# A two-layer decoder on one core: the six blocks between the first cross attention and the causal attention written as one block by quarters, and six of eight experts prepared during the second cross attention

**Profile.** How to read it: one execution, slowest core, us unless ns; L and a number is a source line. 1 busy time by engine, 2 the same in 40 slices (tenths; PEclk the granted TensorE clock), 3 DMA queues, 4 the chain that set the end, 5 groups by cost and what they waited for, 6 DMA issues and landing times. The chain is left out here.

```text
span 759.6 us, 14820 instructions
## 1 busy us (share of the span) xinstructions
PE 639.3 (84%) x5564; PEld 470.3 (62%) x5564; DVE 607.7 (80%) x1230; ACT 445.8 (59%) x714; POOL 327.6 (43%) x362
## 2 busy tenths in 40 slices
PE   2686989999999266789999869899999978698993
PEld 1475779999988133223333247799999875565663
DVE  4875799999993849898886156999999947899997
ACT  1626679788874014146667617788888735265551
POOL 2581716555587610121112310165555868165631
PEclk9869999999999559799999989999999996799997
DMA  7200000000000000000000000000000003011000
GB/s 245 72 1 2 1 1 2 3 1 2 1 2 1 0 1 0 0 1 1 1 1 1 1 1 1 1 2 2 2 2 2 1 4 104 9 29 56 28 0 28
DMA packets 9369, 11.64 MB, mean 15 GB/s; under 512 B 972, under 2 KB 7256, under 8 KB 9304
## 3 DMA queue, kind: packets, MB, share of 16 engines
q1 hardware_dynamic: 9160, 10.78, 4.7%
q10 hardware_dynamic: 144, 0.01, 0.0%
HBM read 10.26 MB, written 0.52 MB: 14 GB/s over the span
## 5 line engine op out<-in xcount | busy, mean ns | idle before, releaser
L841 ACT ACTIVATE BIG<-BIG,PBIAS 128x512 f32<-128x512 f32 x208 | 141.7, 708 | 28.3 <-DVE BIG L910 28.0
L870 DVE TENSOR_TENSOR RM<-PS,RM 128x512 f32<-128x512 f32 x192 | 128.1, 677 | 14.5 <-ACT BIG L849 10.9
L849 ACT ACTIVATE BIG<-PS 128x512 f32<-128x512 f32 x208 | 120.8, 582 | 23.1 <-PE PS L777 15.8
L910 DVE TENSOR_TENSOR BIG<-BIG,PS 128x512 f32<-128x512 f32 x200 | 131.0, 676 | 0.0
L761 POOL CAST BIG<-BIG 128x512 f16<-128x512 f32 x96 | 58.6, 611 | 137.0 <-ACT BIG L841 133.2
L763 POOL TENSOR_TENSOR BIG<-BIG 128x512 f16<-128x512 f32 x96 | 111.8, 1164 | 7.7
L775 PE MATMUL PS<-QH,CT 128*128 128x256 f16 (+1 forms) x408 | 112.0, 274 | 1.6 <-PEq L645 1.0
L776 PE MATMUL PS<-QL,CT 128*128 128x256 f16 (+1 forms) x408 | 112.0, 275 | 0.0
L777 PE MATMUL PS<-QH,CT 128*128 128x256 f16 (+1 forms) x408 | 111.9, 274 | 0.0
L805 PE MATMUL PS<-VN,BIG 128*128 128x129 f32 x832 | 111.9, 277 | 0.0
L1273 ACT ACTIVATE BIG<-PS 128x1024 f32<-128x1024 f32 (+3 forms) x96 | 73.3, 812 | 64.2 <-PE PS L1219 64.2
(11 more groups left out here) (233 smaller groups left out, 1217.7 us busy)
## 6 DMA issues: line engine op xcount, KB each, us to landing
BIG<-in_L_ffn_W SPq DMA_DIRECT2D x16, 256.0 KB, 3.1
VN<-in_ctx SPq DMA_DIRECT2D x1, 3200.0 KB
SQUARES<-in_squares SPq DMA_DIRECT2D x1, 960.0 KB, 5.3
ROWS_ALL<-in_rows SPq DMA_DIRECT2D x1, 576.0 KB, 6.4
X<-in_x SPq DMA_DIRECT2D x1, 512.0 KB, 4.4
SQUARES<-in_squares SPq DMA_DIRECT2D x1, 512.0 KB, 5.1
out<-X SPq DMA_DIRECT2D x2, 256.0 KB, 2.4
BF_ALL<-in_bf_squares SPq DMA_DIRECT2D x1, 96.0 KB, 5.1
```

What stands on the lines that cost most here:

```text
L841: act.activation(slot(b), slot(b), ACT.Exp, bias=PBIAS[0:rows_of(chunk(b)[1]), :]).then_inc(s_pr, 1)
L849: act.activation(slot(b), score_bank(b), ACT.Copy).then_inc(s_scc, 1)
L870: dve.tensor_tensor(r, score_bank(b), r, ALU.max).then_inc(s_ring, 1)
L910: dve.tensor_tensor(s2, s2, m.unsqueeze(1).broadcast_to([P, 2, QW]), ALU.subtract).then_inc(s_sub, 1)
```

**Timings so far.**

| what | value |
|---|---|
| time, median of 3 (lowest to highest) | 761.79 us (761.37 to 762.28) |
| the profiled execution: its time, and the span of its trace | 761.32 us, 759.6 us |
| busy in the span: PE, DVE, ACT, POOL | 639.3, 607.7, 445.8, 327.6 us |
| mean granted TensorE clock | 0.927 of full speed |
| first cross attention's last reciprocal on DVE | 243.2 us |
| first row maximum of the causal block on DVE | 304.9 us |
| second cross attention's last reciprocal on DVE | 622.7 us |
| first and last splitting of a hidden round on DVE (L1676) | 651.0 and 742.9 us |

**Task.**

```python
x = x + L0_attn(layernorm(x))                       # local attention over windows of 3
x = x + L0_xattn(ctx_1024, layernorm(x))            # cross attention, values @ Wv, + h, layer norm, gamma, beta
x = x + L0_ffn(layernorm(x))                        # real(ifft(fft(x) @ w)) + bias: one 128x128 matrix, MIX
x = x + L1_attn(layernorm(x))                       # causal attention, 16 heads of 8
x = x + L1_xattn(layernorm(x), ctx_1024)            # cross attention
x = x + L1_ffn(layernorm(x))                        # 8 experts, top 2, hidden 512, plus a shared expert
# in L1_ffn, for each e of 8 experts (all tokens go through all experts):
#   h = gelu(flat @ W1[e] + b1[e]);  out += combine[:, e] * (h @ W2[e] + b2[e])
```

**Modification.**

1. The six blocks between the first cross attention and the causal one become one block, whose work goes by quarters of 256 tokens in three norm stages. The value projection, the statistics and the centring of quarters 0 to 2 are issued inside the attention, at fixed steps of its loops after the last scores. Residuals are added by a further product with the identity into the same PSUM bank (the projected values and the mixing product), and norms are applied on ACT with a scale and a bias that POOL prepares. The 16 projections into head rows are issued between the quarters' other work. Clearing of the values' and half of the keys' buffers moves from POOL's memset to ACT, and the copies of keys into per-head places (`keys_apart`) are shared between DVE, which did all of them before, and POOL. Buffers in `BIG` move for this.
2. Experts 0 to 5 are loaded, scaled and split in the second cross attention, each into a place of its own: three at its start, three in pieces between POOL's other work. Experts 6 and 7 are split by POOL at the start of the last block. The step that makes the high part is a copy instead of a product with 1.0.
3. The three hardware loops over pairs of experts are written out, and the copy of the hidden biases goes away.

```diff
-        def attend(finish, meanwhile=None):
+        def attend(finish, meanwhile=None, loads=None, between=None, alongside=None):
...
             with nc.Block() as block:
+                if loads is not None:
+                    block.sync(loads)
...
                             pool.tensor_copy(high, slot(b)).then_inc(s_ph, 1)
                             pool.wait_ge(s_ph, m + 1)
                             pool.tensor_tensor(low, slot(b), high, ALU.subtract).then_inc(s_pl, 1)
+                        elif between is not None:
+                            between(pool, b)
...
                             score(t)
                         if t >= LAG:
                             values(t - LAG)
+                        if alongside is not None:
+                            alongside[0](pe, t)
...
                         if t < ALL:
                             keep(t)
+                        if alongside is not None:
+                            alongside[1](act, t)
 
...
                             shift(t - LAG + 4)
                         if t >= LAG + BLOCKS and (t - LAG) % BLOCKS == 0:
                             divide((t - LAG) // BLOCKS - 1)
+                        if alongside is not None:
+                            alongside[2](dve, t)
...
-        def value_stage(w_value, dst, add, meanwhile=None):
-
...
         QS = work16(0, GROUPS, TOKENS)
         KS = work16(2048, GROUPS, TOKENS)
-        KZ = work16(4096, HEADS, TOKENS)
-        VA = work(12288, TT, HEADS, STRIP)
+        KZ = work16(17920, HEADS, TOKENS)
+        VA = work(13824, TT, HEADS, STRIP)
         PBS = 4
-        PB = work(16384, PBS * HPG, HALF).rearrange("p (s i) q -> p s i q", i=HPG)
+        PB = work(4096, PBS * HPG, HALF).rearrange("p (s i) q -> p s i q", i=HPG)
         HEAD_ROWS = SQUARES[:, 1:9, :].rearrange("p (w g) d -> p w (g d)", w=2)
 
-        AT = [work(2048, TOKENS), work(3072, TOKENS), work(24576, TOKENS), OT[:, :]]
...
         def add_biases(pool):
 
             split_values(pool)
+            pool.wait_ge(s_vsplit, 4)
+            clear_keys(pool, 1)
             pool.tensor_tensor(XN[:, :, :], XN[:, :, :], over_tokens(R["L0_xattn_bv"]), ALU.add).then_inc(s_pb, 1)
             pool.tensor_tensor(X[:, :, :], X[:, :, :], over_tokens(R["L0_xattn_beta"]), ALU.add).then_inc(s_pb, 1)
             head_row_weights(pool)
...
-        attend(keep_out, add_biases)
-        value_stage(W["L0_xattn_Wv"], NAT, XN, meanwhile=ones_in_values)
-
-        norm_stage(NAT, NAT, 1e-5, turn=False, gain=R["L0_xattn_gamma"], pool_after=lambda pool: clear_keys(pool, 0))
-
-        norm_stage(X, XN, 1e-5, pool_after=lambda pool: clear_keys(pool, 1))
-        linear_stage(MIX[:, :], R["L0_ffn_bias"], False)
-
-        norm_stage(X, XN, 1e-5)
+        UNITS = [(g, side, h) for h in range(2) for g in range(GROUPS) for side in (1, 0)]
+        UNIT_BANK = (5, 6, 7, 5, 6, 7, 5, 6, 7, 3, 4, 5, 6, 7, 3, 4)
+        TURN_ORDER = [(1, 0), (1, 1), (1, 2), (1, 3), (2, 0), (2, 1), (2, 2), (3, 0), (2, 3), (3, 1), (3, 2), (3, 3)]
+        STATS_ORDER = [(1, 0), (1, 1), (1, 2), (2, 0), (1, 3), (2, 1), (2, 2), (3, 0), (2, 3), (3, 1), (3, 2), (3, 3)]
...
+        def turn(pe, stage, q):
+            src = ON if stage == 1 else XN
+            if stage > 1:
+                pe.wait_ge(s_ga, APPLY_ORDER.index((stage, q)) + 1)
+            else:
...
+        def project_out(pe, q):
+            pe.wait_ge(s_gk, TURN_ORDER.index((1, q)) + 1)
+            pe.wait_ge(s_pb, 1)
+            for t in of(q):
+                o = in_bank(gain_bank(q), q, t)
+                pe.matmul(o, XT[:, t * P:(t + 1) * P], W["L0_xattn_Wv"], start=True, stop=False)
+                mm = pe.matmul(o, ident[:, :], XN[:, t, :], start=False, stop=True)
+            mm.then_inc(s_gv, 1)
+
+        def statistics(dve, stage, q, eps):
+            m = STATS_ORDER.index((stage, q))
+            if stage == 2:
+                dve.wait_ge(s_gg, q + 1)
+            else:
+                dve.wait_ge(s_gv if stage == 1 else s_gl, q + 1)
+            for t in of(q):
+                src = (in_bank(gain_bank(q), q, t), X[:, t, :], in_bank(mix_bank(q), q, t))[stage - 1]
+                done = dve.bn_stats(ST[:, t, :], src)
+            done.then_inc(s_gst, 1)
+            dve.wait_ge(s_gst, m + 1)
+            for t in of(q):
+                done = dve.bn_aggr(MV[:, t, :], ST[:, t, :])
+            done.then_inc(s_gag, 1)
+            dve.wait_ge(s_gag, m + 1)
+            dve.tensor_scalar(VE[:, own_tiles(q)], MV[:, own_tiles(q), 1], eps, None, ALU.add).then_inc(s_gvar, 1)
+
+        def centre(dve, q):
+            for t in of(q):
+                done = dve.scalar_tensor_tensor(out=NAT[:, t, :], in0=in_bank(gain_bank(q), q, t),
+                                                scalar=MV[:, t, 0:1], in1=R["L0_xattn_gamma"],
+                                                op0=ALU.subtract, op1=ALU.mult)
+            done.then_inc(s_gc, 1)
+
+        def first_norm_pe(pe, t):
+            if t == 106:
+                pe.wait_ge(s_ring, ALL + QCHUNKS - 1)
+                turn(pe, 1, 0)
+            if t == 110:
+                turn(pe, 1, 1)
+            if t == 111:
+                project_out(pe, 0)
+            if t == 115:
+                project_out(pe, 1)
+            if t == 119:
+                turn(pe, 1, 2)
+            if t == 124:
+                pe.wait_ge(s_ring, ALL + QCHUNKS)
+                project_out(pe, 2)
+
+        def first_norm_act(act, t):
+            if t == 109:
+                keep_turned(act, 1, 0)
+            if t == 113:
+                keep_turned(act, 1, 1)
+            if t == 122:
+                keep_turned(act, 1, 2)
+            if t == ALL + LAG - 1:
+                act.wait_ge(s_pv, 2 * BLOCKS + 22)
+                act.activation(VA.rearrange("p t h s -> p (t h s)"), NOUGHT[:, 0:1].broadcast_to([P, TT * HEADS * STRIP]),
+                               ACT.Copy).then_inc(s_cv0, 1)
+                act.wait_ge(s_pv, 3 * BLOCKS + 4)
+                act.activation(KZ[:, 0:HEADS // 2, :].bitcast(F32).rearrange("p h t -> p (h t)"),
+                               NOUGHT[:, 0:1].broadcast_to([P, HEADS * TOKENS // 4]), ACT.Copy).then_inc(s_ck0, 1)
+
+        def first_norm_dve(dve, t):
+            if t == 117:
+                statistics(dve, 1, 0, 1e-5)
+                centre(dve, 0)
+            if t == 121:
+                statistics(dve, 1, 1, 1e-5)
+                centre(dve, 1)
+            if t == 130:
+                statistics(dve, 1, 2, 1e-5)
+                centre(dve, 2)
+
+        attend(keep_out, add_biases, alongside=(first_norm_pe, first_norm_act, first_norm_dve))
...
         with nc.Block() as block:
...
+                def mix(q):
+                    pe.wait_ge(s_gk, TURN_ORDER.index((2, q)) + 1)
+                    pe.wait_ge(s_gb, q + 1)
+                    if q >= 2:
+                        pe.wait_ge(s_gx, q - 1)
+                    else:
+                        pe.wait_ge(s_gc, 3 + q)
+                    for t in of(q):
+                        o = in_bank(mix_bank(q), q, t)
+                        pe.matmul(o, XT[:, t * P:(t + 1) * P], MIX[:, :], start=True, stop=False)
+                        mm = pe.matmul(o, ident[:, :], X[:, t, :], start=False, stop=True)
+                    mm.then_inc(s_gl, 1)
...
+                def rows(n):
+                    g, side, h = UNITS[n]
+                    before = [m for m in range(n) if UNIT_BANK[m] == UNIT_BANK[n]]
+                    if before:
+                        pe.wait_ge(s_cl, before[-1] + 1)
+                    pe.wait_ge(s_gk, TURN_ORDER.index((3, 2 * h + 1)) + 1)
+                    if UNIT_BANK[n] in (3, 4):
+                        pe.wait_ge(s_gx, QUARTERS)
                     pe.matmul(unit(n)[1], HEAD_ROWS[:, side, g * P:(g + 1) * P], XT[:, h * HALF:(h + 1) * HALF],
                               start=True, stop=True).then_inc(s_cp, 1)
-                for t in range(TT):
-                    pe.matmul(PS[:, 6 + t // HT, (t % HT) * P:(t % HT + 1) * P], XT[:, t * P:(t + 1) * P],
...
+                turn(pe, 1, 3)
+                project_out(pe, 3)
+                turn(pe, 2, 0)
+                mix(0)
+                turn(pe, 2, 1)
+                mix(1)
+                turn(pe, 2, 2)
+                turn(pe, 3, 0)
+                turn(pe, 2, 3)
+                turn(pe, 3, 1)
+                mix(2)
+                pe.wait_ge(s_cw, 6)
+                rows(0)
+                rows(1)
+                mix(3)
+                rows(2)
+                causal_values(0)
+                rows(3)
+                turn(pe, 3, 2)
+                rows(4)
+                turn(pe, 3, 3)
+                for n in range(5, len(UNITS)):
+                    rows(n)
+                causal_values(1)
 
...
+                def apply(stage, q):
+                    act.wait_ge(s_gnm, APPLY_ORDER.index((stage, q)) + 1)
```

(275 more changed lines are left out.)

124 lines of the change are left out of this document (53 added, 71 removed).

**Effect.** Run time went down by 2.7%.

The changed kernel takes 740.49 us (739.99 to 742.01), the kernel before 761.58 us in the same comparison (761.24 to 762.28): a ratio of 0.9725, 95% interval 0.9708 to 0.9742, or 21.1 us less. It is faster, as forecast; the forecast of 731 us was 9.5 us too low, inside its range.

What follows compares the result with a forecast made beforehand. Hand-overs were taken to bound the six blocks and DVE the experts, with PE limiting these afterwards. 761.8 - 16 (blocks) - 16 (experts) + 1 (second attention) = 731 us, 8 times in 10 between 721 and 742 us.

Steps and rivals of the forecast that it cites:

- the fast rounds of 4.1 us free of POOL: Among the experts: a DVE unit takes 4.1 us when POOL is idle, 8.4 us while POOL splits weights.
- The six blocks are bound by hand-overs, so overlap pays: Between first cross attention and causal block: no engine is full, quarters let neighbours' chains overlap; net gain 16 us.
- a block 20 us sooner: Between first cross attention and causal block: the stretch by quarters ends some 20 us sooner.
- the window of 63.5 us: From 241.5 us, before the causal block: PE busy 33.8 us, DVE 43.0 us, granted clock 0.69.
- The attention's 4 us: First cross attention, PE full: projection of three quarters plus identity products costs about 4 us, at 3.8 us for eight.
- The block's length as 22 us until the last quarter is through its three norms, then 16 us of head-row products and 5 us of key copies, 43 us: Block before the causal one: last quarter's norms 22 us, 16 head-row products at 1.0 us, key copies behind, about 43 us.
- Among the experts DVE is the limit at 12.5 us an expert, and PE becomes it: Last block: DVE busy 95.4 of 102 us; without POOL's work it needs 8.2 us an expert and PE limits.
- The forecast of 12 to 15 us: Among the experts: gain from taking POOL's work away, with PE the limit at 87.3 us in the 102 us.
- The earlier start: Among the experts: PE's earlier start and the absent loops together give about 2 us more.
- A late split may delay PE by 1 us in the second attention: Second cross attention: POOL has idle time for the weights; a late split there may delay PE by 1 us.
- The other side, over 20 us lost in the second attention: Second attention: POOL's weight pieces delay PE and slow DVE, over 20 us lost, giving 764 us; slower had chance 0.02.

**Why the prediction was right in direction and ten microseconds too low.**

**The main cause of the measured 21.1 us.** Two gains of about the same size, the six blocks' hand-overs cut short and POOL's weight splitting taken away from beside DVE's work, and one loss. (1) Between the first cross attention's last reciprocal and the causal block's first row maximum 61.7 us became 47.8. The stage was bound by hand-overs between engines: PE was busy for 32.0 of 61.7 us, and 36.3 us passed before its first head-row product, the product that gives the causal block its queries and keys; now 21.0 us pass. With this block by quarters alone, and the experts as before, the kernel took 751.76 us, 9.4 us less than before. With the three quarters' first norm taken out of the attention again the changed kernel took 745.75 us instead of 740.49: 6.0 us of the stage's gain are work hidden behind the attention, which grew by 2.4 us for it. The other 7.9 us belong to the rewriting into one block. That they come from quarters overlapping fits the trace, but norms moved to ACT and residuals moved to PE are part of the same rewriting, and no run separates them. (2) In the last block the stretch from the first to the last splitting of a hidden round fell from 91.9 to 82.2 us, because POOL no longer works beside DVE. With POOL operations of the same kind put back on buffers that nobody reads, the stretch was 91.4 us and the kernel 751.74 us. With only the loops written out in the kernel before, it took 762.08 us, the same as before. Another 3.0 us came from the start of that block. There DVE computes the gate with operations between SBUF operands; five of them in a row took 10.4 us before and 7.4 us after. That less POOL work beside them is the reason is read from the timelines and not isolated by a run. (3) The second cross attention takes 164.8 us instead of 161.4, because POOL's weight work is not free there: in the kernel with the block by quarters alone it took 161.4 us.

The trace of the kernel before shows the contention in the last block by instruction. Durations in ns (lowest, median, highest) of the subtraction of a hidden round, from two SBUF operands, and of the attention's shift, with one operand in SBUF and one in PSUM:

```profile
L1676 DVE TENSOR_TENSOR BIG<-BIG x32: 671/682/2621, 651.0 to 742.9; 128x512 f16<-128x512 f32 x32
L910 DVE TENSOR_TENSOR BIG<-BIG,PS x200: 668/677/681, 108.7 to 611.9; 128x512 f32<-128x512 f32 x100
```

The subtraction takes 0.67 us alone and up to 2.62 us while POOL splits weights, whereas the shift takes 0.67 to 0.68 us in all 200 cases, with POOL at work or not. POOL's timeline around one slow pair of subtractions, the two that began at 680.71 us and took 3.88 us:

```profile
678.81 2.69 POOL L1440 TENSOR_TENSOR BIG<-BIG,FACTORS 128x1024 f16<-128x1024 f32 x1 [4.99 <-PE PS L1513]
681.58 2.46 POOL L1442 TENSOR_TENSOR BIG<-BIG 128x1024 f16<-128x1024 f32 x1
684.00 2.34 POOL L1436 TENSOR_TENSOR BIG<-BIG,FACTORS 128x1024 f32<-128x1024 f32 x1
```

Not every overlap slows DVE. The forecast called the fast rounds of 4.1 us free of POOL, and they are not, to their end: two subtractions that began at 678.47 us took their usual 1.28 us though POOL's first operation began at 678.81 us, and there POOL's operation was the longer one, 2.69 us where one of the same kind took 1.89 us at 638.97 us. The Trainium skill, "SBUF — State Buffer", section "Who interferes with whom", states that a DVE instruction with two SBUF inputs contends with a GpSimd instruction that reads SBUF, and one with at most one SBUF input, outside the two-port modes, does not. The trace agrees for these two instructions: 0.67 us against up to 2.62 us for the subtraction, and never more than 0.68 us for the shift.

**The six blocks are bound by hand-overs, so overlap pays: right in kind, 3 us too much.** The forecast was a block 20 us sooner and an attention 4 us longer. Measured in the two profiles were 13.9 us and 1.1 us, and 0.9 us more in the causal block. Of the 20 us, 1.8 us were never in this stage: the window of 63.5 us that the forecast shortened to 43 opens 1.7 us before the attention's last reciprocal, and from the reciprocal on there were 61.7 us to save from. The attention's 4 us were priced too low by their own rate, since three quarters with their identity products are twelve products, 5.7 us at 3.8 us for eight, and too high by what was measured. That rate, 429 ns a record, belongs to a stage with a granted clock of 0.69; inside the attention, at a clock of 1.00, the same products took 288 ns. Compared at the same clock in the attention's first 5 us, what was moved inside costs 2.4 us (163.4 us without it, 165.8 us with it); the 1.1 us of the two profiles has the changed kernel at 1.00 there and the kernel before at 0.66.

**The block's length as 22 us until the last quarter is through its three norms, then 16 us of head-row products and 5 us of key copies, 43 us: the first term was mis-sized, and the last.** Measured were 29.1, 11.3 and 7.4 us, 47.8 in all. After 18.8 us, at a granted clock of 0.57, PE hardly waits for others any more, but only the first two of the four quarters have then reached their third transposition. From there on PE is full, for 21.6 us (busy 20.8): besides the 16 head-row products it still had the mixing products of quarters 2 and 3 (counted from 0), with their identity products, two transpositions and the value products to do, and the first head rows ran at a low clock (1.48 us each at 266.4 us, 0.87 later). The last quarter's mixing products waited in PE's queue: by the waits in the code their inputs were there at 264.4 us, but they began at 269.2 us, behind quarter 2's and two head rows, and the last quarter's third transposition came 29.1 us after the reciprocal. By then 5 of the 16 head rows were done, which is why only 11.3 us were left behind it. The error was to add up one quarter's path and one group of products, where PE's whole remaining work set the end. The tail was 7.4 us, and POOL's key copies set it: with four of them left out, PE's idle time ahead of the causal block shrank from 6.37 to 3.60 us and the stage from 47.8 to 44.9 us.

**Among the experts DVE is the limit at 12.5 us an expert, and PE becomes it: right, and the first of the sizes too high.** DVE's units (a round of splitting and adding up, two an expert) took 4.1 and 8.4 us in turn. They now come every 5.27 us, 10.5 us an expert, with PE busy 80.0 of 82.2 us. The forecast of 12 to 15 us took nearly all of PE's idle time in a window of 102 us for removable. But the first units, up to 668.5 us in the kernel before, run before POOL's slices have slowed them and gained nothing; the stretch gave 9.7 us. The earlier start gave 3.0 us where 2 us were forecast together with the loops, and the loops gave nothing.

**A late split may delay PE by 1 us in the second attention: named, but mis-sized at a third.** It cost 3.4 us. 1.1 us is the wait that I named, PE waiting for POOL's split of the probabilities (2.1 us became 3.2). Most of the rest, 1.2 us and 0.8 us, is two waits of PE for DVE that I had not seen: the attention does have DVE operations with two SBUF operands, the joining of the maxima at the end of a chunk. The first of them falls just when POOL still splits the third expert. Lines of DVE's timeline, kernel before and then after:

```profile
479.97 0.69 DVE L875 TENSOR_TENSOR RM<-RM 128x512 f32<-128x512 f32 x1
480.70 0.42 DVE L879 TENSOR_TENSOR RJ<-RM 128x256 f32<-128x256 f32 x1
```

```profile
467.94 1.09 DVE L886 TENSOR_TENSOR RM<-RM 128x512 f32<-128x512 f32 x1
469.06 1.26 DVE L890 TENSOR_TENSOR RJ<-RM 128x256 f32<-128x256 f32 x1
```

They take 2.35 us instead of 1.11, and PE's wait for them grows from 0.5 to 1.7 us. That the excess is this contention was read from the trace, by the same pattern as among the experts; no run isolated it from the rest of POOL's weight work.

**The other side, over 20 us lost in the second attention:** this did not happen. Nearly all of DVE's work there has an operand in PSUM, and beside POOL's weight pieces none of the changed kernel's 100 shifts took more than 0.68 us.

**The 9.5 us in all.** The first two stages gave 12.8 us where 16 were forecast, the experts' block 12.7 where 16 were forecast, the second attention cost 3.4 where 1 was forecast, and the rest is 1.1 us ahead of the change and smaller steps.

**What to carry to other kernels.**

Before you price a second engine's work as free because that engine is idle, look at what the busy engine does beside it: group DVE's durations of one instruction by whether POOL was at work, and move POOL's work to a stage where DVE reads PSUM. Then look in that stage for the few instructions that do not. When many small stages become one block, list all that the in-order engine must still do from the moment it no longer waits, not only the largest group, and see which engine finishes last before the next block. Before you compare a stage's length in two profiles, compare its granted clock at the start.

**What the runs showed of the hardware that I had not expected.**

- Hardware loops of three iterations on five engines cost nothing measurable: ratio 1.0003 (0.9989 to 1.0017) when written out.
- The contention cost DVE more than POOL. In the kernel with POOL's load put back, two of DVE's subtractions took 3.88 us instead of 1.28, while POOL's operations of one kind there took 2.39 to 2.87 us. DVE's cast, with a single SBUF operand, suffered too: two took 2.44 us instead of 0.75. At 0.37 us each, against 0.64 us for a subtraction of the same shape, it may run in one of the two-port modes that the rule above excepts; no row names the mode.
- POOL copied 32x512 fp16 elements in 0.65 us each (2.61 for four), where DVE took 0.31 (1.23 for four), or 0.58 with POOL copying at the same time (2.33 for four).
- The part before the first attention varied between 80.1 and 83.0 us among the profiles, and between 80.1 and 82.4 us with exactly the same code there. It is as large as some effects looked for here, so distances between landmarks told more than total times.
- Such a distance can move too. In the first attention's first 5 us the granted clock was 0.66 or 0.67 in five of the seven profiles and 1.00 in the other two, and the same attention code took 165.8 us in two profiles of the first kind and 164.2 us in both of the second.
